# The expert choice of a Macaron block: one chain of VectorE steps rewritten, ranks slot by slot, 24 weight rows widened to 128

**Profiler page.** The page is one execution under the profiler, slowest core; times in us unless marked ns, Lnnn a source line. Parts: engine busy times, 40 slices in busy tenths (PEclk is TensorE's granted clock), DMA queues, the critical chain, the costliest instruction groups (busy, mean ns, idle before and its releaser), DMA issues.

```text
span 256.1 us, 7254 instructions
## 1 busy us (share of the span) xinstructions
PE 238.5 (93%) x2627; PEld 180.5 (71%) x2650; DVE 209.0 (82%) x499; ACT 168.0 (66%) x322; POOL 70.5 (28%) x124
## 2 busy tenths in 40 slices
PE   6699897999889999999999999999998899998995
PEld 2554356985758878878788787787887788754364
DVE  3868789987768999989999999999999437378783
ACT  2747762275787888879889798897988400355740
POOL 5220146000002435433444434344355000300310
PEclk9999999999999999999999999999999999999999
DMA  6999200001201103416034160341506420000005
GB/s 225 237 315 367 39 0 4 0 3 34 50 0 44 45 9 77 79 41 123 0 81 83 41 123 0 72 93 41 111 19 78 44 41 3 0 0 4 0 0 166
DMA packets 34793, 17.22 MB, mean 67 GB/s; under 512 B 25484, under 2 KB 34520, under 8 KB 34520
## 3 DMA queue, kind: packets, MB, share of 16 engines
q1 hardware_dynamic: 33576, 15.81, 27.5%
q10 hardware_dynamic: 1200, 1.18, 1.4%
HBM read 7.55 MB, written 1.05 MB: 34 GB/s over the span
## 4 chain that ended last, share of the span: by engine, by line
PE 68%; DVE 19%; ACT 4%; DMA 3%; issue 3%; SPq 1%; DVEq 0%
PE bank L1065 12%; PE bank L850 9%; PE bank L1140 8%; PE bank L878 7%; PE bank L1056 7%; PE bank L1055 4%; PE bank L1079 3%; DMA cT<-in_L_ffn_w_dram 3%; PE bank L1078 3%; PE bank L973 3%; PE bank L1080 3%; PE bank L1012 3%; PE bank L1057 2%; DVE pT_lo L754 2%; DVE nmax L749 2%
## 5 line engine op out<-in xcount | busy, mean ns | idle before, releaser
L501 ACT ACTIVATE prob<-bank,nmax 128x384 f32<-128x384 f32 (+3 forms) x128 | 62.2, 527 | 8.3 <-DVE nmax L745 6.8
L754 DVE TENSOR_TENSOR pT_lo<-bank,pT_hi 128x512 f16<-128x512 f32 x80 | 54.7, 684 | 3.1 <-ACT pT_hi L507 2.4
L507 ACT CAST pT_hi<-bank 128x512 f16<-128x512 f32 x80 | 46.7, 584 | 11.1 <-PE bank L1065 10.7
L1065 PE MATMUL bank<-ident,prob 128*128 128x128 f32 x320 | 50.5, 280 | 0.6 <-ACT prob L501 0.6
L384 POOL TENSOR_TENSOR cst<-craw,rsum 128x256 f32<-128x256 f32 x30 | 18.4, 612 | 95.0 <-DVE craw L763 95.0
L1078 PE MATMUL bank<-lat,pT_hi 128*128 128x65 bf16 x320 | 37.7, 193 | 2.3 <-DVE pT_lo L754 2.3
L1079 PE MATMUL bank<-lat,pT_hi 128*128 128x64 bf16 x320 | 37.8, 195 | 0.0
L1056 PE MATMUL bank<-latT_lo,wqo 128*128 128x384 bf16 (+3 forms) x128 | 36.6, 299 | 1.2
L1080 PE MATMUL bank<-lat,pT_lo 128*128 128x65 bf16 x320 | 37.5, 192 | 0.0
L1078 PEld LDWEIGHTS bank<-lat,pT_hi 128*128 128x128 f16 x320 | 30.1, 96 | 7.2 <-DVE pT_lo L754 2.0
L745 DVE TENSOR_REDUCE nmax<-bank 128x1 f32<-128x512 f32 (+1 forms) x48 | 32.7, 683 | 1.9 <-PE bank L1057 1.9
(11 more groups left out here) (173 smaller groups left out, 472.0 us busy)
## 6 DMA issues: line engine op xcount, KB each, us to landing
wqo<-stage SPq DMA_DIRECT2D x64, 64.0 KB, 2.1
wqo<-in_L_attn_W_q_dram SPq DMA_DIRECT2D x1, 2048.0 KB, 9.3
wqo<-in_L_attn_W_o_dram SPq DMA_DIRECT2D x1, 2048.0 KB, 14.8
out_dram<-X SPq DMA_DIRECT2D x8, 128.0 KB, 1.9
X<-in_L_attn_x_dram ACTq DMA_DIRECT2D x1, 512.0 KB, 7.0
cT<-in_L_attn_W_uk_dram SPq DMA_DIRECT2D x1, 512.0 KB, 10.8
cT<-in_L_attn_W_uv_dram SPq DMA_DIRECT2D x1, 512.0 KB, 10.7
cT<-in_L_ffn_w_dram SPq DMA_DIRECT2D x1, 384.0 KB, 4.9
```

Of the source, the lines that this page charges most:

```text
L501: last = nc.scalar.activation(prob[:, u % 2, cols], bank[SCORE_BANK[u]][:, cols], ACT.Exp, bias=nmax[:, u, n:n + 1])
L507: nc.scalar.copy(pT_hi[:, j % 2, :], bank[3 + j % 2][:, :]).then_inc(pThi_ready, 1)
L754: nc.vector.tensor_tensor(pT_lo[:, j % 2, :], bank[3 + j % 2][:, :], pT_hi[:, j % 2, :], ALU.subtract).then_inc(pTlo_ready, 1)
L1065: last = nc.tensor.transpose(bank[3 + j % 2][:, blk(k)], prob[:, j % 2, blk(k)], ident[:, :])
```

**Starting point.**

| what | value |
|---|---|
| three runs | 257.52, 259.30, 259.41 us, median 259.30 |
| profiled execution | 257.85 us, span 256.1 us |
| PE / VectorE / ScalarE / GpSimd busy | 93% / 82% / 66% / 28% |
| granted TensorE clock | 1.00 |
| chain of waits, by engine | PE 68%, VectorE 19%, ScalarE 4%, DMA 3% |
| ScalarE function-table loads, second expert layer | start 228.90 (before Silu), 231.37 (before Exp), 236.61 (before Silu), 1.28 us each |
| exponential of that layer | starts 233.72 |

**Task.**

```python
def _L0_ffn_ref(hidden_states, gate_w, w1, w2, w3):
    cap = math.ceil(T / E * CAP_FACTOR)
    logits = x @ gate_w.T
    probs = jax.nn.softmax(logits, axis=-1)
    rw, sel = jax.lax.top_k(probs, TOP_K)
    rw = rw / rw.sum(axis=-1, keepdims=True)
    def per_expert(e, we1, we2, we3):
        mask = sel.T == e
        fm = mask.ravel()
        pos = jnp.cumsum(fm) - 1
        slot_idx = jnp.where(fm & (pos < cap), pos, cap)
        ...
        h = jax.nn.silu(xs @ we1.T * (xs @ we3.T)) @ we2.T
        w = jnp.where(valid, rw[tok, slot], 0.0)
        return (tok, h * w[:, None])
    ...
x = x + 0.5 * _L0_ffn_ref(_layernorm(x, axis=-1), ...)
x = x + _L0_attn_ref(_layernorm(x, axis=-1), ...)
x = x + 0.5 * _L0_ffn_ref(_layernorm(x, axis=-1), ...)
```

**Modification.** The exponential, sum, reciprocal and two products for the shares become two hyperbolic tangents and one VectorE step. The mask of the first choice for the second pass is one step in place of two. The places are counted slot by slot: a blank matmul and the first choice's 16 matmuls go ahead of the first half of hidden unit 3, and 8 matmuls for the second choice stay behind it. The weights of the two slots are no longer summed: 48 rows (2 parts x 2 slots x 12 experts) are padded with zeros to 128, so that the transposes, `wgtT` and `sel` have 128 rows. GpSimd clears the padding and writes three more diagonals of `sel` at the start.

```diff
-        sel = sb("sel", [2 * E, FC, P], BF16)
+        sel = sb("sel", [P, FC, P], BF16)
...
-        wgt_hl = sb("wgt_hl", [P, NB, 2, E], BF16)
-        wgtT = sb("wgtT", [2 * E, T], BF16)
+        wgt_hl = sb("wgt_hl", [P, NB, P], BF16)
+        wgtT = sb("wgtT", [P, T], BF16)
...
@@ -331,6 +328,7 @@
             nc.gpsimd.memset(maskneg[:, :], 0.0)
             nc.gpsimd.memset(sel[:, :, :], 0.0)
             nc.gpsimd.memset(lat[:, :, LAT:LAT + 1], 1.0)
+            nc.gpsimd.memset(wgt_hl[:, :, :], 0.0)
             nc.gpsimd.iota(rank_i[:, :, :], pattern=[[0, NB], [-1, E]], base=E, channel_multiplier=0).then_inc(const_step, 1)
             pool.wait_ge(const_step, 1)
             nc.gpsimd.affine_select(out=ident[:, :], in_=ident[:, :], compare_op=ALU.not_equal, fill=1.0,
@@ -344,8 +342,11 @@
                                     base=0, pattern=[[EPC, FC], [1, EPC], [0, F]], channel_multiplier=-1).then_inc(const_step, 1)
             pool.wait_ge(const_step, 2)
             nc.gpsimd.tensor_copy(identb[:, :], ident[:, :])
-            nc.gpsimd.affine_select(out=sel[:, :, :], in_=sel[:, :, :], compare_op=ALU.not_equal, fill=1.0,
-                                    base=E, pattern=[[EPC, FC], [1, EPC], [0, F]], channel_multiplier=-1).then_inc(consts, 1)
+            for row in range(1, 4):
+                if row > 1:
+                    pool.wait_ge(sel_rows, row - 1)
+                nc.gpsimd.affine_select(out=sel[:, :, :], in_=sel[:, :, :], compare_op=ALU.not_equal, fill=1.0, base=row * E,
+                                        pattern=[[EPC, FC], [1, EPC], [0, F]], channel_multiplier=-1).then_inc(sel_rows, 1)
 
             def ffn(L):
                 for c in range(DC):
@@ -439,7 +440,8 @@
                 silu(0)
                 silu(1)
                 act.wait_ge(dlt_ready[L], 1)
-                nc.scalar.activation(e2[:, :], dlt[:, :], ACT.Exp).then_inc(e2_ready[L], 1)
+                nc.scalar.activation(share[:, 0, :], dlt[:, :], ACT.Tanh, scale=-0.5)
+                nc.scalar.activation(share[:, 1, :], dlt[:, :], ACT.Tanh, scale=0.5).then_inc(share_ready[L], 1)
                 copy_h1(2)
                 copy_h1(3)
                 silu(2)
@@ -609,13 +611,15 @@
             def over_experts(v):
                 return v.unsqueeze(2).to_broadcast([P, NB, E])
 
-            def choose(src, k):
+            def choose(L, src, k):
 
                 link(nc.vector.reduce_max(top[:, k, :], src, AX.X))
                 link(nc.vector.tensor_tensor(eq[:, :, :], src, over_experts(top[:, k, :]), ALU.is_equal))
                 link(nc.vector.tensor_tensor(tb[:, :, :], eq[:, :, :], rank[:, :, :], ALU.mult))
                 link(nc.vector.reduce_max(tr[:, k, :], tb[:, :, :], AX.X))
-                link(nc.vector.tensor_tensor(chosen[:, k, :, :], tb[:, :, :], over_experts(tr[:, k, :]), ALU.is_equal))
+                nc.vector.tensor_tensor(chosen[:, k, :, :], tb[:, :, :], over_experts(tr[:, k, :]),
+                                        ALU.is_equal).then_inc(chosen_ready[L], 1)
+                dve.wait_ge(chosen_ready[L], k + 1)
 
             def ffn(L):
                 def product(s):
@@ -643,35 +647,30 @@
                 dve.wait_ge(lg_ps[L], 1)
                 link(nc.vector.tensor_reduce(lg[:, :, :], bank[6][:, 0:NB * 3 * E].rearrange("p (n r e) -> p n e r", n=NB, r=3),
                                              AX.X, ALU.add))
-                choose(lg[:, :, :], 0)
-                link(nc.vector.tensor_scalar(cp[:, :, :], chosen[:, 0, :, :], -0.5, -2.0 * HUGE, ALU.add, ALU.mult))
-                link(nc.vector.tensor_tensor(l2[:, :, :], lg[:, :, :], cp[:, :, :], ALU.min))
-                choose(l2[:, :, :], 1)
+                choose(L, lg[:, :, :], 0)
+                link(nc.vector.scalar_tensor_tensor(
+                    out=l2[:, :, :].rearrange("p n e -> p (n e)"), in0=chosen[:, 0, :, :].rearrange("p n e -> p (n e)"),
+                    scalar=-HUGE, in1=lg[:, :, :].rearrange("p n e -> p (n e)"), op0=ALU.mult, op1=ALU.add))
+                choose(L, l2[:, :, :], 1)
                 nc.vector.tensor_tensor(dlt[:, :], top[:, 1, :], top[:, 0, :], ALU.subtract).then_inc(dlt_ready[L], 1)
-                dve.wait_ge(dlt_ready[L], 1)
-
-
-                dve.wait_ge(e2_ready[L], 1)
-                link(nc.vector.tensor_scalar_add(den[:, :], e2[:, :], 1.0))
-                link(nc.vector.reciprocal(rec[:, :], den[:, :]))
-                nc.vector.tensor_scalar(rw[:, 0, :], rec[:, :], 0.5, None, ALU.mult)
-                link(nc.vector.scalar_tensor_tensor(out=rw[:, 1, :], in0=rec[:, :], scalar=0.5, in1=e2[:, :],
-                                                    op0=ALU.mult, op1=ALU.mult))
+
+                dve.wait_ge(share_ready[L], 1)
+                nc.vector.tensor_scalar(rw[:, :, :], share[:, :, :], 0.25, 0.25, ALU.mult, ALU.add)
                 dve.wait_ge(pos_ps[L], 1)
                 link(nc.vector.scalar_tensor_tensor(
                     out=kept[:, :, :, :].rearrange("p s n e -> p (s n e)"), in0=bank[5][:, 0:2 * NB * E],
                     scalar=float(CAP), in1=chosen[:, :, :, :].rearrange("p s n e -> p (s n e)"),
                     op0=ALU.is_le, op1=ALU.mult))
-                for k in range(2):
-                    last = nc.vector.tensor_tensor(kept[:, k, :, :], kept[:, k, :, :], over_experts(rw[:, k, :]), ALU.mult)
-                link(last)
-                link(nc.vector.tensor_tensor(wgt[:, :, :], kept[:, 0, :, :], kept[:, 1, :, :], ALU.add))
-                link(nc.vector.tensor_copy(wgt_hl[:, :, 0, :], wgt[:, :, :]))
-                nc.vector.tensor_tensor(wgt_hl[:, :, 1, :], wgt[:, :, :], wgt_hl[:, :, 0, :],
-                                        ALU.subtract).then_inc(wgt_ready[L], 1)
+                link(nc.vector.tensor_tensor(kept[:, :, :, :].rearrange("p s n e -> p (s n) e"),
+                                             kept[:, :, :, :].rearrange("p s n e -> p (s n) e"),
+                                             rw[:, :, :].rearrange("p s n -> p (s n)").unsqueeze(2).to_broadcast([P, 2 * NB, E]),
+                                             ALU.mult))
+                hi, lo = (wgt_hl[:, :, part * 2 * E:(part + 1) * 2 * E].rearrange("p n (s e) -> p s n e", s=2) for part in range(2))
+                link(nc.vector.tensor_copy(hi, kept[:, :, :, :]))
+                nc.vector.tensor_tensor(lo, kept[:, :, :, :], hi, ALU.subtract).then_inc(wgt_ready[L], 1)
                 product(2)
                 dve.wait_ge(wgtT_ps[L], 1)
-                nc.vector.tensor_copy(wgtT[:, :], bank[6][0:2 * E, :].bitcast(BF16)).then_inc(wgtT_ready[L], 1)
+                nc.vector.tensor_copy(wgtT[:, :], bank[6][:, :].bitcast(BF16)).then_inc(wgtT_ready[L], 1)
                 product(3)
                 weigh(0)
                 weigh(1)
@@ -703,7 +702,7 @@
             nc.vector.tensor_copy(gateT[:, :, :], bank[5][:, GATE_AT:GATE_AT + DC * E].rearrange("p (c e) -> p c e", c=DC)).then_inc(w_lo, 1)
             normalise_tokens(0, 1)
             split_xT(0)
-            dve.wait_ge(consts, 1)
+            dve.wait_ge(sel_rows, 3)
             ffn(0)
 
             statistics(0, NB - 1, NB)
@@ -912,22 +911,33 @@
                         pe.wait_ge(x_added[1], NB)
                     transpose_xn(2 * L, 1, 4)
 
+                FIRST, SECOND = (slice(k * NB * E, (k + 1) * NB * E) for k in range(2))
+
+                def rank_within(k, start, stop):
+                    pe.wait_ge(chosen_ready[L], k + 1)
+                    dst = bank[5][:, (FIRST, SECOND)[k]]
+                    picks = chosen[:, k, :, :].rearrange("p n e -> p (n e)")
+                    mm(dst, tri[:, :], picks, start=start, stop=False)
+                    for n in range(1, NB):
+                        last = mm(dst[:, n * E:NB * E], onesb[:, :], picks[:, 0:(NB - n) * E], start=False, stop=stop and n == NB - 1)
+                    return last
+
+                def positions_of_first():
+                    pe.wait_ge(chosen_ready[L], 1)
+                    blank = wgt_hl[:, 0:3, P // 2:P]
+                    mm(bank[5][:, 0:2 * NB * E].rearrange("p (n c) -> p n c", n=3), tri[:, :], blank, start=True, stop=False)
+                    rank_within(0, False, False)
+                    for n in range(NB):
+                        mm(bank[5][:, SECOND].rearrange("p (n e) -> p n e", n=NB), onesb[:, :],
+                           chosen[:, 0, n, :].unsqueeze(1).to_broadcast([P, NB, E]), start=False, stop=False)
+
                 def positions():
-
-
-                    pe.wait_ge(dlt_ready[L], 1)
-                    picks = chosen[:, :, :, :].rearrange("p s n e -> p (s n e)")
-                    G = 2 * NB
-                    mm(bank[5][:, 0:G * E], tri[:, :], picks, start=True, stop=False)
-                    for k in range(1, G):
-                        last = mm(bank[5][:, k * E:G * E], onesb[:, :], picks[:, 0:(G - k) * E], start=False, stop=(k == G - 1))
```

(21 more changed lines are left out.)

**Outcome.** Change in run time: -1.1%.

The changed kernel takes 255.72 us (median of four runs, 254.78 to 256.85) against 258.88 us for the kernel before (four runs, 257.52 to 259.41): a ratio of 0.9885, 95% interval 0.9842 to 0.9928. The profiled executions are 254.78 us (span 252.8) and 257.85 us (span 256.1).

The account below looks back on a forecast made before the run. Bound: each expert layer's chain through VectorE to the weights, TensorE to the last hidden unit, then ScalarE and VectorE. About 0.55 us per layer, 1.1 in all, took 259.3 to 258.2, put at 258.0; range 256.3 to 259.8.

Parts of the forecast that it names:

- three terms: Savings counted per expert layer: 0.05 us up to the capacity test, 0.15 us behind it, 0.36 us around the spreads.
- The shorter share arithmetic: VectorE ahead of the capacity test: places ready about as late as before, so shorter arithmetic becomes waiting; 0.05 us saved.
- the price of the counting: TensorE around half of unit 3: 17 small matmuls ahead about 0.93 us, the 8 left some 0.45 us.
- The spreads: TensorE into and out of 24-row spreads: 0.09 us each to go with 128 rows, four on the chain, 0.36 us.
- Behind the test: After the capacity test: the slots' sum, 0.27 us, goes, while two splitting steps take twice the elements; 0.15 us saved.
- The function-table loads: ScalarE: loads were over before the exponential's input came, so whether the tangent needs them doesn't matter; no saving counted.

**Why the prediction was wrong.**

The forecast was 258.0 us, within 1%, out of 0.56 us for each of the two expert layers. The kernel took 255.72 us against 258.88. The layers gave 1.64 and 1.20 us, more than double. Of the three terms two came out near (0.36 and 0.15 us, measured 0.42 and 0.21); the third, 0.05 us, was far too small, and a stall in the first layer had no term.

**Main cause.** The kernel is faster because both expert layers hand the routing weights to TensorE sooner (the stretch from the logits' sum to the weights' transposes fell from 7.32 and 6.89 us to 6.10 in both), and because TensorE no longer loses time at the matmuls that spread them (the stretch from there to the last hidden unit fell from 7.34 to 6.92). Together that is 2.84 us of the 3.3 us by which the profiled spans differ; nearly all the rest lies at the start and at the end of the span (0.18 and 0.26), where runs differ without the change too (12.28 and 12.06 us at the end of two runs of the old choice).

**The step that failed: "The shorter share arithmetic therefore turns into waiting; I count 0.05 us for it."** The prediction held that the places would be ready about as late as before, so that a shorter VectorE chain would only wait for them. Its sum had 0.05 us for all that is saved up to the capacity test; measured were 0.58 us in the second layer and 1.01 in the first. The places were not as late: from the start of the logits' sum they took 4.56 us in place of 5.07. The single counting before began at 4.16 us and held TensorE for 0.77; the second counting in the changed kernel begins at 4.18 and holds it for 0.24. What the prediction had wrong is the price of the counting. The prediction took it from a row of 15 matmuls in 0.82 us, 0.055 each, so 0.93 us for the 17 matmuls ahead of half of unit 3 and 0.45 for the 8 behind it; measured were 0.67 and 0.24. Two things were wrong with that price. The row runs from its first start to its last end, and most of a small matmul's own 0.21 us overlaps the next: up to the start of the next hidden matmul the 15 took 0.68 us (233.84 to 234.52), 0.045 each, which would give 0.77 and 0.36. And the new matmuls are narrower: the 15 moved 1440 columns in these 0.68 us, 0.47 ns a column, which gives 0.66 us for the 1392 columns of the 17 and 0.20 for the 432 of the 8.

**What the runs show of this saving.** The test starts behind the later of the shares and the places, and the change brought both forward. With the shares put back to the exponential and its four VectorE steps, the test waited for the shares and the weights came 0.23 us later in each layer, so the share arithmetic was not hidden. The mask's one step in place of two shortens VectorE by 0.25 us, but that isn't shown to be its worth: VectorE stands 0.20 us for the places in the changed kernel, and by the trace taking the mask step back alone would cost less than 0.1 us (an estimate; it was not run).

**Counting slot by slot.** The prediction took it for roughly neutral. With one counting of 16 matmuls that waits for the second mask, the stretch was 0.04 to 0.06 us longer, so against such a counting it is. The extra matmuls ahead cost about what the shorter second counting saves. The kernel before counted later, though: it waited for the difference of the logits behind the mask, and its counting began 0.23 us after the start of that step, against 0.02 us in the run just named. By estimate from these two numbers the slot-by-slot counting is some 0.25 us ahead of the old one; that old wait was not put back in a run.

**The first layer's extra 0.44 us was not foreseen.** VectorE of the kernel before stood 0.49 us between the last share step and the test, in the first layer only. The rows that the prediction drew on were the second layer's, and the sum took one layer twice. Eight tiny instructions more at VectorE's start removed this stall (7.32 to 6.87 us) with the choice unchanged. That points to how the program before it is laid out, and the changed kernel, which shows no such stall, has other instructions there; but it is one run, the stall wasn't found at any other place, and its mechanism stays open.

**The spreads.** Predicted were 0.36 us in each layer for four switches between 128 and 24 rows; measured were 0.42 and 0.41. With the 128 rows alone, put into the old kernel, this stretch fell from 7.34 to 6.92 us. So the gaps came from the switch of shape and not from late weights. The Trainium skill, TensorEngine Tiling (Array Packing), Key Properties, says that changing the tiling mode drains TensorE. If a spread of 24 rows counts as another mode, which no row names, each switch would by that rule let the array run empty before the next matmuls; the trace agrees, with 0.42 us without a weight load at each switch and about 0.1 us of it lost to matmuls.

**Behind the test.** Predicted were 0.15 us, measured 0.21 in each layer.

**The function-table loads.** The prediction left them out of the sum, rightly. With an extra exponential that brought both 1.28 us loads back into each layer, neither stretch moved by more than 0.01 us.

By stretches, for both layers together: 1.16 us up to the capacity test (0.58 in each layer), 0.43 more there in the first layer with its stall, 0.42 behind the test and 0.83 at the spreads, which makes the 2.84 us. The 0.83 is shown by the run with the 128 rows alone. The 1.16 can't be split among mask, shares and counting by adding, since the test follows the later of two engines.

**What to carry to other kernels.**

Price a run of small matmuls by their starts, up to the start of what comes next, and not by the row's length, which holds the last one's full latency; and price it by columns when the new matmuls are of another width. Where a step waits for two engines, work out how much sooner each of them comes: it follows the later one. Where a matmul of few rows stands between full ones, padding its operands with zeros to 128 rows can be cheaper than the switch of shape (0.42 us in each layer here): look for weight loads that are not underneath the matmuls before them. Before the saving of one layer is counted twice, read the second occurrence of the stage too: here the same instructions took 0.43 us more in the first layer.

**What the runs showed of the hardware.**

**The start decides most of the spread between runs of the changed kernel and its variants.** Their first layer begins 19.92 to 22.74 us into the span, but from there to the end they take 232.9 us, and 233.4 with the shares by exponential. The weights that TensorE turns first come at different times, and TensorE's granted clock then differs. The changed kernel's profile, first transposes and the stretch from 9 to 13 us (columns: stretch, its length, then busy us and count of PE, PEld, DVE, ACT, POOL, then granted clock, DMA share, GB/s):

```profile
7.04 1.50 PE L998 MATMUL bank<-ident,cT 128*128 128x128 f32 x12 [1.84 <-DMA cT<-in_L_ffn_w_dram]
```

```profile
9.00:13.00 4.00, 2.48 (x19) 1.66 (x17) 3.93 (x12) 3.32 (x8) 2.20 (x2) 1.00 1.12 237
```

The same in the run with the shares by exponential, whose edit lies in the share steps alone but which began its first layer 2.82 us later, with TensorE idle for 3.76 us before and then at 1.2 GHz (0.50):

```profile
8.90 2.79 PE L1003 MATMUL bank<-ident,cT 128*128 128x128 f32 x12 [3.76 <-DMA cT<-in_L_ffn_w_dram]
```

```profile
9.00:13.00 4.00, 4.00 (x20) 4.00 (x21) 2.43 (x5) 2.33 (x5) 0.00 (x0) 0.50 0.68 121
```

Late weights aren't the only way: with eight more clearings on VectorE the first transposes began at 7.15 us, but TensorE was busy for only 2.16 of the 4 us from 9 to 13, its granted clock from 13 to 20 us was 0.76 on average, between 1.2 and 2.4 GHz, and the first layer began at 21.95 us.

**A stall of about 0.5 us on VectorE that names no releaser but the instruction before it** came with two programs that have the same VectorE instructions up to it (0.49 and 0.50 us, ahead of the same instruction) and was gone in the one run with eight instructions put ahead.

**The tangent needed no function-table load behind Silu, and the exponential did**: the changed kernel has one load of 1.28 us in each expert layer, before Silu, and the kernel before has three in each.
